# Reordering the head and dropping the crossed evictions of a gated, per-image 3x3 masked convolution

## The diff under test

The two small loads that the gate's weights need go from SyncE's queue, where they stood ahead of image 0, to ScalarE's queue. VectorE takes the step to the total right after the group's sums are weighed, ahead of the sums of tile 3, and does the last of these sums after tile 0's first seed. Tile 0's last b chunk is finished at the end of tile 0 and not at the start of tile 1. Some of TensorE's zero products are shorter or left out. In tiles 18 to 22 the second s chunk is evicted in two instructions like all others, and each tile but the first and the last is stored with one transfer.

```diff
--- before.py
+++ after.py
@@ -103,12 +103,8 @@
 S_END = S_ABOVE + C
 
 
-def crossed(k, c):
-    return TAIL <= k < TILES - 1 and c == S_CHUNKS - 1
-
-
 def stores(k):
-    return 3 if k == 0 or crossed(k, S_CHUNKS - 1) else 1
+    return 3 if k == 0 else 1
 
 
 def landed(k):
@@ -116,8 +112,7 @@
 
 
 def evictions(k, c):
-    return (sum(1 if crossed(j, i) else 2 for j in range(k) for i in range(S_CHUNKS))
-            + sum(1 if crossed(k, i) else 2 for i in range(c)))
+    return 2 * (S_CHUNKS * k + c)
 
 
 def b_rows(c):
@@ -336,9 +331,6 @@
 
         @block.sync
         def _(sp):
-            sp.dma_start(gate_one[:, :], early.rearrange("(q j t) e -> q j (t e)", j=1, t=PER).broadcast_to(
-                [QUAD, GROUP, PER * E_END])).then_inc(gate_one_in, 16)
-            sp.dma_start(wide_sb[:, 0:W_BIAS], wide[:, 0:W_BIAS]).then_inc(ident_in, 16)
             for t in range(PER):
                 sp.dma_start(image0[:, t, :], x_image0[t]).then_inc(image0_in[t], 16)
 
@@ -349,12 +341,6 @@
             def store(k, first=0, end=H):
                 sp.dma_start(out_tiles[k // PER, k % PER][:, first * W:end * W],
                              xout[:, k % OUT_BUFS, first * W:end * W]).then_inc(stored[k % OUT_BUFS], 16)
-
-            def store_crossed(k, first, end):
-
-                for own, other in (HALVES, HALVES[::-1]):
-                    sp.dma_start(out_tiles[k // PER, k % PER][own, first * W:end * W],
-                                 xout[other, k % OUT_BUFS, first * W:end * W]).then_inc(stored[k % OUT_BUFS], 16)
 
             load(0).then_inc(loaded[0], 16)
             load(1).then_inc(loaded[1], 16)
@@ -375,11 +361,7 @@
                     load(k + IN_BUFS).then_inc(loaded[k % IN_BUFS], 16)
                 sp.wait_ge(d_out, k + 1)
                 sp.wait_ge(s_out, evictions(k, S_CHUNKS))
-                if crossed(k, S_CHUNKS - 1):
-                    first, end = s_rows(S_CHUNKS - 1)
-                    store(k, 0, first)
-                    store_crossed(k, first, end)
-                elif k == 0:
+                if k == 0:
                     store(k, 0, TOP_B)
                     store(k, b_rows(2)[0], H)
                 else:
@@ -625,18 +607,18 @@
             dve.wait_ge(mask_set, 1)
             dve.wait_ge(filt_mm, 1)
             weigh_cells(0)
+            total_step(0)
             dve.wait_ge(loaded[PER], 16)
-            sum_direct(PER, 0, 3)
-            total_step(0)
-            sum_direct(PER, 3, 5)
+            sum_direct(PER, 0, 2)
             gained_step(0)
-            sum_direct(PER, 5, DCT).then_inc(cells_done, 1)
+            sum_direct(PER, 2, 4)
             dve.wait_ge(wide_in, 16)
             coef_steps(0)
             dve.wait_ge(coef_done, 1)
             dve.wait_ge(pad_zeroed, 1)
             vec.tensor_scalar(acc_d(), above_rows(0, 0, D_ROWS), weight(0, UP), bias[:, 0:1],
                               ALU.mult, ALU.add).then_inc(seeded_d, 1)
+            sum_direct(PER, 4, DCT).then_inc(cells_done, 1)
 
             def tap(k, which):
 
@@ -668,7 +650,7 @@
             for k in range(TILES):
                 g, t = k // PER, k % PER
                 ahead = g + 1 < NGROUP
-                if k > 0:
+                if k > 1:
                     finish_b(k - 1, 2)
                 tap(k, LEFT_UP).then_inc(tap0_done, 1)
                 if k == 0:
@@ -686,6 +668,8 @@
                 if t == 1 and ahead:
                     total_step(g + 1)
                 tap(k, LEFT).then_inc(d_out, 1)
+                if k == 0:
+                    finish_b(k, 2)
                 if k + AHEAD < TILES - 1:
                     sum_ahead(k + AHEAD)
                 if t == 0 and g + 1 < LAST:
@@ -696,6 +680,9 @@
         @block.scalar
         def _(act):
             sca = nc.scalar
+            sca.dma_start(gate_one[:, :], early.rearrange("(q j t) e -> q j (t e)", j=1, t=PER).broadcast_to(
+                [QUAD, GROUP, PER * E_END])).then_inc(gate_one_in, 16)
+            sca.dma_start(wide_sb[:, 0:W_BIAS], wide[:, 0:W_BIAS]).then_inc(ident_in, 16)
             sca.dma_start(early_sb[:, :], early[:, E_GATE2:E_END]).then_inc(early_in, 16)
             sca.dma_start(narrow_sb[:, :], narrow).then_inc(narrow_in, 16)
             act.wait_ge(zeroed, 1)
@@ -761,10 +748,6 @@
                 act.wait_ge(conv_s, S_CHUNKS * k + c + 1)
                 if k >= OUT_BUFS:
                     act.wait_ge(stored[k % OUT_BUFS], landed(k))
-                if crossed(k, c):
-                    sca.activation(xout[:, k % OUT_BUFS, first * W:end * W], acc_s(c), ACT.Identity,
-                                   bias=bias[:, k % PER:k % PER + 1]).then_inc(s_out, 1)
-                    return
                 for own, other in (HALVES, HALVES[::-1]):
                     sca.activation(xout[own, k % OUT_BUFS, first * W:end * W], acc_s(c)[other, :], ACT.Identity,
                                    bias=bias[other, k % PER:k % PER + 1]).then_inc(s_out, 1)
@@ -939,13 +922,14 @@
             keep_warm(1)
             pe.wait_ge(wide_in, 16)
             mix(0)
-            keep_warm(1)
+            keep_warm(1, BANK // 2)
             hide(0)
             keep_warm(1, BANK // 2)
             make_taps(0)
             keep_warm(1, BANK // 4)
             spread_taps(0)
-            keep_warm(2)
+            keep_warm(1)
+            keep_warm(1, BANK // 4)
 
             for k in range(TILES):
                 g, t = k // PER, k % PER
```

## The program it belongs to

```python
g = relu(bn2(einsum('nchw,oc->nohw', x, wg1))).mean(axis=(2, 3))
xg = relu(tanh(g @ wg2.T + bg2)) + beta        # only xg[0] is used
param = bounds_from(round(xg[0, :31] / xg[0].sum() * c), c)
filt = basis[i] where param[i] <= channel < param[i + 1]
xp = x.reshape(n, c, 7, h // 7, 7, w // 7).mean(axis=(3, 5))
y = relu(bn1(sum(xp * filt, axis=(2, 3)) @ w1d[:, :, 1].T + b1d))
x = x * y[:, :, None, None] + x
t = relu(bn(x.mean(axis=(2, 3)) @ w1.T))
wt = (t @ w2.T + b2).reshape(b * DIM, 1, 3, 3) * MASK   # left-up, up, right-up, left
out = depthwise_conv(x, wt) + bias
```

## Where the time went without the edit

| | before |
|---|---|
| time, median of 3 | 201.74 us (201.43 to 202.69) |
| the profiled execution | 202.76 us, span 200.9 us |
| busy: TensorE, VectorE, ScalarE, GpSimd | 183.9, 168.1, 148.4, 132.5 us |
| granted TensorE clock, mean | 0.983 |
| moved | 79.26 MB, mean 395 GB/s |
| GB/s by slices of 5.02 us: 0 and 1, then 2 to 33 | 125, 358, then 367 to 440 |
| GB/s by slices, 34 to 39 | 378, 258, 299, 288, 364, 276 |
| chain that ended last | PE 29%, DMA 21%, issue 15%, ACT 12%, DVE 12%, POOL 5% |

### Profiler output for the unedited kernel

One profiled execution on the slowest core, in us unless ns is written; L12 is line 12 of the kernel. 1 busy time (PEld: TensorE's weight loads), 2 busy tenths in 40 slices (PEclk: granted clock), 3 DMA queues, 4 the chain that ended last, 5 costly groups with the idle time before them and its releaser, 6 DMA issues.

```text
span 200.9 us, 4458 instructions
## 1 busy us (share of the span) xinstructions
PE 183.9 (92%) x1678; PEld 104.0 (52%) x1678; DVE 168.1 (84%) x265; ACT 148.4 (74%) x249; POOL 132.5 (66%) x113
## 2 busy tenths in 40 slices
PE   7999999998999999999999999996889799999940
PEld 3548663645645564456445654553546355566520
DVE  3419778999999989999999999996997799889970
ACT  2021017779999989998999899989696796689840
POOL 0333019998699979997999789769767893083000
PEclk9999996999999999999999999999999999999996
DMA  5999999999999999999999999999999999967797
GB/s 125 358 427 421 429 427 436 412 421 367 402 420 427 413 432 440 410 424 430 420 415 420 414 415 420 430 410 406 420 415 436 437 418 424 378 258 299 288 364 276
DMA packets 9621, 79.26 MB, mean 395 GB/s; under 512 B 1248, under 2 KB 2528, under 8 KB 3712
## 3 DMA queue, kind: packets, MB, share of 16 engines
q1 hardware_dynamic: 9440, 78.88, 95.9%
q10 hardware_dynamic: 160, 0.10, 0.2%
HBM read 40.44 MB, written 38.54 MB: 393 GB/s over the span
## 4 chain that ended last, share of the span: by engine, by line
PE 29%; DMA 21%; issue 15%; ACT 12%; DVE 12%; POOL 5%; SPq 3%; DVEq 0%; POOLq 0%; ACTq 0%
DMA xin<-x 21%; PE banks L905 12%; PE banks L914 9%; ACT banks L735 7%; POOL halves L417 4%; ACT xout L769 3%; DVE xout L664 3%; DVE xout L654 2%; PE banks L889 2%; DVE banks L654 2%; PE banks L833 2%; PE banks L896 2%; SPq L346 1%; DVE stats L542 1%; PE banks L875 1%
## 5 line engine op out<-in xcount | busy, mean ns | idle before, releaser
L905 PE MATMUL banks<-xin,diag 64*64 64x495 f32 x576 | 129.7, 584 | 6.6 <-POOL diag L440 5.3
L914 PE MATMUL banks<-xin,diag 64*64 64x385 f32 (+1 forms) x768 | 133.3, 490 | 0.0
L417 POOL TENSOR_TENSOR halves<-xin 128x1568 f32<-128x1568 f32 (+1 forms) x22 | 73.9, 3358 | 27.0 <-DMA xin<-x 27.0
L735 ACT ACTIVATE banks<-xin,wide_sb,coef 128x504 f32<-128x504 f32 x95 | 76.4, 831 | 9.0 <-DVE coef L588 5.0
L914 PEld LDWEIGHTS banks<-xin,diag 64*64 64x64 f32 x768 | 50.2, 133 | 33.7 <-issue 20.6
L769 ACT ACTIVATE xout<-banks,wide_sb 64x392 f32<-64x392 f32 x86 | 50.1, 583 | 8.7 <-PE banks L914 6.7
L664 DVE SCALAR_TENSOR_TENSOR xout<-xin,coef,banks 128x495 f32<-128x495 f32 x72 | 52.2, 725 | 3.8 <-PE banks L905 3.7
L654 DVE SCALAR_TENSOR_TENSOR banks<-xin,coef,banks 128x825 f32<-128x825 f32 x48 | 51.7, 1077 | 2.6 <-ACT banks L735 2.5
L905 PEld LDWEIGHTS banks<-xin,diag 64*64 64x64 f32 x576 | 37.5, 133 | 21.4 <-POOL diag L440 11.0
L422 POOL TENSOR_TENSOR halves<-halves 128x784 f32<-128x784 f32 x18 | 33.3, 1850 | 1.4
L654 DVE SCALAR_TENSOR_TENSOR xout<-xin,coef,banks 128x825 f32<-128x825 f32 x24 | 25.6, 1067 | 0.0
(11 more groups left out here) (83 smaller groups left out, 113.7 us busy)
## 6 DMA issues: line engine op xcount, KB each, us to landing
xin<-x SPq DMA_DIRECT2D x23, 1568.0 KB, 18.5
out<-xout SPq DMA_DIRECT2D x17, 1568.0 KB, 19.5
out<-xout SPq DMA_DIRECT2D x5, 1372.0 KB, 5.1
xout<-x SPq DMA_DIRECT2D x3, 392.0 KB, 4.4
xin<-x SPq DMA_DIRECT2D x1, 1120.0 KB, 14.2
out<-xout SPq DMA_DIRECT2D x10, 98.0 KB, 5.5
out<-xout SPq DMA_DIRECT2D x1, 924.0 KB, 4.5
out<-xout SPq DMA_DIRECT2D x1, 644.0 KB, 10.0
```

Of the source, the lines that this page charges most:

```text
L417: eng.tensor_tensor(halves[:, j % 2, first:end, :], cells[:, :, 0, :], cells[:, :, 1, :], ALU.add).then_inc(once_folded, 1)
L735: return sca.activation(acc, above_rows(k, first, end), ACT.Identity, bias=bias[:, k % PER:k % PER + 1], scale=weight(k, UP))
L905: ins = mm(to[own], diag[own, k % DIAGS, which, :], grid(k)[own, irows, cols], start=False, stop=(which == RIGHT_UP), skip_group_check=True)
L914: ins = mm(to[other], diag[own, k % DIAGS, which, :], grid(k)[own, irows, cols], start=(which == UP), stop=(which == LEFT), skip_group_che ...
```

## Forecast, written ahead of the run

The prediction took transfers near 420 GB/s to bound the middle, with late folds waiting for loads. Its terms, -1.0 (earlier stream) - 0.3 (earlier computing) + 0.5 (evictions) = -0.8 us, gave 200.9 us, range 199.0 to 202.6.

## On the chip

The edit saved 0.61% of the run time.

| | before | after |
|---|---|---|
| time, median of 20 runs each | 201.92 us (199.96 to 204.53) | 200.19 us (199.70 to 202.25) |
| ratio | | 0.9939, 95% interval 0.9914 to 0.9963 |
| the profiled execution | 202.76 us, span 200.9 us | 201.95 us, span 200.2 us |
| granted TensorE clock in it | 0.983 | 0.964 |
| busy: TensorE, VectorE, ScalarE | 183.9, 168.1, 148.4 us | 186.2, 167.7, 151.0 us |

The change is worth 0.61%, or 1.2 us of 201.92 (0.0061 x 201.92). Here and in the experiments the ratio is taken from the fast runs, without those over 1.5% above the fastest of their kernel, so that it need not be the quotient of the medians, which lie 1.7 us apart here. Both profiled executions lie above the medians of their kernels, by 0.8 and 1.8 us, so that small differences between these two traces have to be held against others.

The account below looks back on a forecast made before the run.

Parts of the forecast that it names:

- the step from the profile: Middle: GpSimd's folds wait for loads, the chain binding from a load issued at 127.59 us, so an earlier stream counts fully.
- The stream starts 1.37 us earlier, less what the small transfers take: 1.0 us: Head: image 0's loads go first, at 0.73 instead of 2.10 us; credited 1.0 us faster after the small transfers' share.
- The first product comes some 3 us earlier: Head: TensorE's 3.24 us of zeros shrink and the total precedes a tile's sums, so tile 0 starts some 3 us earlier.
- Earlier computing mostly deepens the queue: 0.3 us: Head: most of the earlier first product only deepens the queue of transfers; credited 0.3 us more.
- The additional evictions cost 0.1 us for each of five tiles, 0.5 us: Tail: a second eviction adds about 0.5 us per tile, mostly taken up by ScalarE's idle time; charged 0.5 us in all.
- The fewer stores: Tail: the small stores that go lie off the path, transfers being below their peak there; no gain credited.
- The rival for slower: Tail: TensorE waits for both evictions, 0.5 us per tile, and the queue swallows the head; about 203.8 us, slower's chance 0.10.

## Looking back

### Why the forecast came out, and where its terms were wrong

The forecast was 0.8 us faster, 200.9 us with a range of 199.0 to 202.6. Measured were 1.2 us faster and 200.19 us. Direction and range were right. That the sum came so near is in part luck: measured one by one its three parts give 1.2, 0.8 and 0.1 us faster, and the whole head measures 1.4 and not their sum. Of its three terms, though, one was wrong, one was too small, and one had the right mechanism and a size that the runs bound only loosely.

**The main cause: the new order of the queues in the head brings the stream of tile loads forward.** With the queues alone reordered the kernel took 1.2 us less (ratio 0.9941, 0.9908 to 0.9974), as much as the whole change, while its first product came no earlier (33.17 against 33.13 us) and its first 30 us moved 374 GB/s against 366. With the whole new head, queues and computing, and the tail as before, it took 1.4 us less (0.9932); 0.6 MB of additional loads ahead of the first tile took 1.15 us of that back (0.9989), or 0.1 to 2.2 us with both intervals. The runs bear the step from the profile out in its direction: from about 120 us on GpSimd's folds wait for loads, and loads that start later make the end later. That the size is the same at both ends they do not settle. Single traces don't show it, since they differ by chance: the load of tile 22 was folded at 151.80 and 149.50 us in two traces of the kernel before, and at 150.01 and 149.10 us in two of the changed one.

**"The stream starts 1.37 us earlier, less what the small transfers take: 1.0 us."** The mechanism held, the size is not settled to better than half. The bytes say less than 1.0: by 30 us the changed kernel had moved 373 GB/s x 30 us, the kernel before 366, which is 0.21 MB or 0.5 us at 425 GB/s. The times say 1.2 us, with an interval of 0.5 to 1.9. What the small loads pay for it was left out: the gate's weights now queue with image 0. They landed 3.5 to 4.6 us after their issue in the six traces with the new order, where it had been 2.4 to 2.6, so that VectorE placed them at 4.97 to 6.13 us and not at 3.95 to 4.24. The Trainium skill, "DMA: Bandwidth & Descriptors", section "Issuing engines are not separate DMA queues", states that transfers issued from different engines run on the same 16 DMA engines and interleave. These traces agree, by the 3.5 to 4.6 us against 2.4 to 2.6. The gate itself gained nothing from the earlier image and lost little by the later weights: ScalarE took up its sums at 11.4 to 12.5 us with the new order and at 11.6 to 12.4 with the old one.

**"The first product comes some 3 us earlier."** This step failed. It came 0.5 us earlier in the first traces (32.62 against 33.13 us) and 0.3 us earlier in a second trace of each kernel (31.89 against 32.21). The forecast took the zeros ahead of tile 0 at 3.24 us (3.39 in the timeline below), but they stood at half clock in that trace (granted 0.55 from 30 to 32 us, 0.50 from 32 to 33), after a run of small products and zeros. In the second trace of the kernel before, at the full clock, the same four took 1.96 us. The timeline of TensorE, first trace and then second:

```profile
29.82 3.39 PE L833 MATMUL banks<-zeros 128*128 128x512 f32 x4
```

```profile
30.02 1.96 PE L833 MATMUL banks<-zeros 128*128 128x512 f32 x4
```

With the shorter zeros at the full clock TensorE then waits 0.87 us for ScalarE's seed, so not all that the zeros give up is gained. In the first trace of the changed kernel the clock was at half again (granted 0.50 from 30 to 32 us).

**"Earlier computing mostly deepens the queue: 0.3 us."** Too small. The computing side of the new head alone was worth 0.8 us (ratio 0.9960, 0.9933 to 0.9988). How it comes about is only partly shown, and a deeper queue of transfers is not the likely way. At a like mean granted clock the kernel before and the one with only the new computing had the same median: 200.79 and 200.67 us at 0.985 or more, 201.30 and 201.29 from there down to 0.975; under that they had 202.76 and 201.47, the last from two runs only. But six of the 12 runs with the new computing were in the highest group, and only 5 of 58 of the kernel before. So most of the 0.8 us goes with a higher clock. Finishing tile 0's last chunk early also lets the tenth tile's load go out at 39.3 us and not at 42.1. In one trace of a kernel with the old computing, where the clock had fallen in the head and that load went out at 44.17 us, the transfers fell to 173 GB/s for 2 us, which fits the nine loads ahead having run out. That the earlier load guards against such moments was not tested.

**"The additional evictions cost 0.1 us for each of five tiles, 0.5 us."** This term was wrong. With the tail alone changed the ratio was 0.9994 (0.9960 to 1.0028), which alone would leave room for 0.5 us, but the last five tiles took VectorE 30.69 us where they had taken 30.62. ScalarE's waits before its seeds, 0.23 and 0.21 us per tile, were spare time of nearly the size that the second eviction needs (0.5 us), and ScalarE's timeline after the change shows the seeds back to back and VectorE's 5.44 us per tile untouched. The forecast saw that slack and charged a rest of 0.1 us all the same. The fewer stores, which the forecast put off the path, gave some 0.4 us at the end: in all three traces with the new tail the span ended 7.7 to 7.8 us after the start of VectorE's last tap, in the seven with the old one 8.1 to 8.2 us. In the times alone that is not clear of noise. The Trainium skill, "DMA: Bandwidth & Descriptors", section "Rules for kernel authors", advises one transfer over 128 partitions in place of two to disjoint halves. These traces agree, by the 0.4 us.

**The rival for slower,** that TensorE's wait for both evictions would cost 0.5 us per tail tile, did not occur: five tail tiles took 0.07 us more in all.

**What the clock adds.** In 58 runs beside the experiments the kernel before took 200.79, 201.30 and 202.76 us (medians of 5, 29 and 24 runs at a mean granted clock of at least 0.985, of 0.975 to 0.985, and under that); the changed kernel took 199.99, 200.37 and 202.10 us (9, 9 and 2 runs). So the gain is 0.7 to 0.9 us at a like clock, and the rest of the difference goes with more runs at a high clock. The computing of the new head goes with these: over all the kernels run, 31 of 68 runs with the new computing were at 0.985 or more, and 8 of 82 with the old. At that clock the kernel before took 200.79 us, with only the new computing 200.67 (6 runs), with the whole new head 200.17 (7) and with the whole change 199.99, so that the queues give some 0.5 us there. These are few runs, on more than one chip, and which edit of the computing raises the clock was not tested.

### What to carry to other kernels

Where a late stage waits for the last loads of a saturated stream, look at the very first transfers: here image 0 and the tile loads, issued 1.3 to 1.4 us earlier, came back as 1.2 us (0.5 to 1.9) at the end, 200 us later. Charge an additional instruction only for what goes beyond the idle time in front of the next one on its engine; here about 0.5 us of work fitted into 0.44 us of waits and cost nothing that could be measured. Before a difference of half a per cent is read from two traces, hold each trace against the median of its kernel, and look for what only that execution had, above all a low clock under the very rows that are to be priced.

### What was not expected of the hardware

The transfers have a thin patch with their engines busy: in the changed kernel they moved 282 GB/s at a busy share of 1.06 from 52 to 54 us, against 427 from 60 to 150 us. All traces show one between 42 and 56 us, when the first stores join the loads. With the new head, loads and stores issued between 47 and 55 us took 10.6 to 14.3 us to land, so work was waiting; what slows the transfers was not found.

TensorE's granted clock falls for some microseconds in some executions and not in others of the same kernel. It fell to 0.59 in tile 17 after 1.84 us without a product, while in the first trace of the kernel before it stayed whole after 2.45 us without one. In the three traces where it fell between 140 and 152 us, tile 18 was 0.7 to 1.5 us later (11.1 to 11.8 us from the fold of tile 22 to tile 18's last tap, against 10.3 to 10.4 in the other seven).
